# Moved transfers, stores on another queue and a rearranged end in an eight-core transformer layer

## What was changed

Bias additions of tiles 0 to 3 are issued within the first up-projection instead of ahead of it. The five weight loads for the next chunk go from the last slots of an up-projection to the down-projection; the loads of a chunk's first two head pairs go there too. Tiles 0 and 1 add their residual on VectorE from a load into two free tiles (as tiles 12 to 15 did) instead of by an accumulating load. ScalarE's queue issues the experts' stores, and ScalarE makes both output copies of the last expert. Spilled rows come back during expert 3 instead of 1. Gathers of the last stage are issued earlier, ten instead of eight in the first batch and the rest in one batch. The mean is no longer formed between sum and square; the square takes the sum with a scale of -D.

```diff
+DIRECT = (0, 1, *range(NT - 4, NT))
+B2_ADD = {(_first[t] + 5 if t >= 4 else up_slot(0, 24 + 2 * t)): t for t in range(NT)}
-NORM2 = [{_second[t] + (early if t < NT - 4 else late): t for t in range(NT)} for early, late in zip(_early, _late)]
+NORM2 = [{_second[t] + (late if t in DIRECT else early): t for t in range(NT)} for early, late in zip(_early, _late)]
...
+    elif _i % NP < 2:
+        LOAD_K[FFN0 + 64 * (_i // NP - 2) + 44 + _i % NP] = LOAD_V[FFN0 + 64 * (_i // NP - 2) + 46 + _i % NP] = _i
...
+LOAD_W2 = {(10 * p + 9 if p < 4 else up_slot(0, 6 * p - 20) if p < 8 else up_slot(0, 23 + p)): p for p in range(16)}
 TAKEN_LAST = LAST_VALUES[-1] + 2
 
 LOAD_W2 = {NU * p + 9 if p < 8 else up_slot(0, 6 * (p - 7)) if p < 12 else up_slot(0, 20 + p): p for p in range(16)}
...
+    def added(self, t):
+        i = DIRECT.index(t)
+        return (self.x0s[:, 8 + t, :] if t < 2 else self.xr[:, t % 2, :]), 16 * (i // 2 + 1), i
...
+            if e and u == 16 * e:
+                store(k, act, NST * e - 1)
...
+            if e == NE - 1:
+                act.wait_ge(k.expert_out, 2 * n + 2)
+                act.activation(k.osb[:, n % 3, 512:1024], k.pob[1][:], AF.Copy, bias=0.0, scale=1.0
+                               ).then_inc(k.out_right, 1)
+            if n > NST * e:
+                store(k, act, n - 1)
+    store(k, act, NST * NE - 1)
+
+def store(k, act, n):
+    act.wait_ge(k.out_left, n + 1)
+    act.wait_ge(k.out_right, n + 1)
+    act.dma_start(out=bass.AP(k.os.tensor, 128 * n * D, [[D, 128], [1, D]]), in_=k.osb[:, n % 3, :]
+                  ).then_inc(k.d_os[n % 3], 16)
...
# vector_experts: the last expert's copies and the sums between them
-        for n in range(NST * e, NST * e + NST):
-            if e == NE - 1:
-                vector_sum(k, v, row)
-                row += 1
...
+        if e < NE - 1:
+            for n in range(NST * e, NST * e + NST):
...
-            v.wait_ge(k.total, t + 1)
-            v.tensor_scalar_mul(k.stats[:, t, 0:1], k.stats[:, t, 0:1], -1.0 / D).then_inc(k.centred, 1)
...
# scalar_end
-            act.wait_ge(k.centred, t + 1)
-            act.activation(k.sq[:, t, :], k.u(t), AF.Square, bias=k.stats[:, t, 0:1], scale=1.0,
+            act.wait_ge(k.total, t + 1)
+            act.activation(k.sq[:, t, :], k.u(t), AF.Square, bias=k.stats[:, t, 0:1], scale=-float(D),
...
# gpsimd_front
-        if FFN0 < s <= FFN1 and (s - 1 - FFN0) % 64 < 32:
+        if FFN0 < s <= FFN1 and (s - 1 - FFN0) % 64 < (32 if s > up_slot(CH - 1, 0) else 32 - NW1):
...
+        if FFN0 <= s < FFN0 + 64 * (CH - 1) and 50 <= q < 50 + 2 * NW1 and q % 2 == 0:
+            g.wait_ge(k.upped, 32 * c + 32)
+            load_w1(k, g, 32 * c + 32 + (q - 50) // 2)
...
# gpsimd_experts and gpsimd_sums
-        if e == 1:
+        if e == 3:
             for t in range(SPILL):
...
-    for t in range(8):
+    for t in range(10):
         gather_last(k, g, t)
...
-        for t in range(min(t0 + 8, NT) if i else 8, min(t1 + 8, NT)):
-            gather_last(k, g, t)
+        if i == 0:
+            for t in range(10, NT):
+                gather_last(k, g, t)
...
-        if 1 <= i <= 15:
-            g.wait_ge(k.gated, 16 * (NE - 1) + i)
+        if 2 <= i <= 15:
+            g.wait_ge(k.gated, 16 * (NE - 1) + 2 * i // 3)
...
# sync_front
         if s == FFN0:
             sp.wait_ge(k.valued, NPRO)
-            for t in range(8, RT):
-                load_x(k, sp, t)
+            load_xr(k, sp, 0)
+            load_xr(k, sp, 1)
+        if s == up_slot(0, 31):
             sp.wait_ge(k.d_gc, 32)
...
-        if s == down_slot(0, 0, 0, 0):
+        if s == up_slot(0, 40):
             sp.wait_ge(k.zeroed, 1)
...
+        if t in DIRECT:
+            if t < 2:
+                sp.wait_ge(k.x_added, t + 1)
+                load_x(k, sp, t + 8)
...
# sync_experts
-        for n in range(NST * e, NST * e + NST):
-            sp.wait_ge(k.out_left, n + 1)
-            sp.wait_ge(k.out_right, n + 1)
-            sp.dma_start(out=bass.AP(k.os.tensor, 128 * n * D, [[D, 128], [1, D]]), in_=k.osb[:, n % 3, :]
-                         ).then_inc(k.d_os[n % 3], 16)
```

More of the change, by code:

```diff
@@ L128 @@
 LOAD_K, LOAD_V = {}, {}
-for _i in range(3, NPAIR):
-    LOAD_K[pair_slot(_i - 3) + 4 if _i < NPRO + 2 else pair_slot(_i - 2) + NU] = _i
 for _i in range(2, NPAIR):
-    LOAD_V[pair_slot(_i - 2) + 4 if _i < NPRO + 2 else LAST_VALUES[_i - 2] + 1] = _i
+    if _i < NPRO + 2:
+        if _i > 2:
+            LOAD_K[pair_slot(_i - 3) + 4] = _i
+        LOAD_V[pair_slot(_i - 2) + 4] = _i
+    elif _i % NP < 2:
+        LOAD_K[FFN0 + 64 * (_i // NP - 2) + 44 + _i % NP] = LOAD_V[FFN0 + 64 * (_i // NP - 2) + 46 + _i % NP] = _i
+    else:
+        LOAD_K[pair_slot(_i - 2) + NU] = _i
+        LOAD_V[LAST_VALUES[_i - 2] + 1] = _i
+LOAD_W2 = {(10 * p + 9 if p < 4 else up_slot(0, 6 * p - 20) if p < 8 else up_slot(0, 23 + p)): p for p in range(16)}
 TAKEN_LAST = LAST_VALUES[-1] + 2
@@ L401, in semaphores @@
         self.total = sem("total")
-        self.centred = sem("centred")
         self.done_odd = sem("done_odd")
@@ L823, in vector_norm2 @@
     t = XADD.get(s)
-    if t is not None and t >= NT - 4:
+    if t in DIRECT:
         x = k.x(t)
-        v.wait_ge(k.d_xr[t % 2], 16 * ((t - NT + 4) // 2 + 1))
+        xr, count, _ = k.added(t)
+        v.wait_ge(k.d_xr[t % 2], count)
         v.wait_ge(k.add2, t + 1)
-        v.tensor_add(x, x, k.xr[:, t % 2, :]).then_inc(k.x_added, 1)
+        v.tensor_add(x, x, xr).then_inc(k.x_added, 1)
     t = SUMS3.get(s)
@@ L831, in vector_norm2 @@
         x, b = k.x(t), k.bn6[:, 4 + t % 2, :]
-        if t < NT - 4:
-            v.wait_ge(k.d_xa[t % 2], 16 * (t // 2 + 1))
+        if t in DIRECT:
+            v.wait_ge(k.x_added, k.added(t)[2] + 1)
         else:
-            v.wait_ge(k.x_added, t - NT + 5)
+            v.wait_ge(k.d_xa[t % 2], 16 * (t // 2))
         v.bn_stats(b[:, 0:6], x[:, 0:512]).then_inc(k.sums3, 1)
@@ L943, in vector_experts @@
                 row += 1
-        for n in range(NST * e, NST * e + NST):
-            if e == NE - 1:
-                vector_sum(k, v, row)
-                row += 1
[L948 to L954, removed]
+        if e < NE - 1:
+            for n in range(NST * e, NST * e + NST):
+                v.wait_ge(k.expert_out, 2 * n + 2)
+                if n >= 3:
+                    v.wait_ge(k.d_os[n % 3], 16 * (n // 3))
+                v.tensor_copy(k.osb[:, n % 3, 512:1024], k.pob[1][:]).then_inc(k.out_right, 1)
     while row < 2 * NT:
@@ L986, in vector_finish @@
         x = k.u(t)
-        v.wait_ge(k.scale_step, 3 * group_of(t) + 3)
-        v.tensor_scalar(x, x, k.stats[:, t, 0:1], k.inv[:, t:t + 1], ALU.add, ALU.mult).then_inc(k.done_odd, 1)
+        v.wait_ge(k.scale_step, 4 * group_of(t) + 4)
+        v.tensor_scalar(x, x, k.inv[:, t:t + 1], k.shift[:, t:t + 1], ALU.mult, ALU.add).then_inc(k.done_odd, 1)
 GROUPS = ((0, 4), (4, 8), (8, 12), (12, 14), (14, 16))
@@ L1022, in scalar_finish @@
         x = k.u(t)
-        act.wait_ge(k.scale_step, 3 * group_of(t) + 3)
+        act.wait_ge(k.scale_step, 4 * group_of(t) + 4)
         act.activation(x, x, AF.Identity, bias=k.shift[:, t:t + 1], scale=k.inv[:, t:t + 1]).then_inc(k.done_even, 1)
@@ L1046, in gpsimd_front @@
             load_w1(k, g, (s - 44) // 2)
+        c, q = divmod(s - FFN0, 64)
+        if FFN0 <= s < FFN0 + 64 * (CH - 1) and 50 <= q < 50 + 2 * NW1 and q % 2 == 0:
+            g.wait_ge(k.upped, 32 * c + 32)
+            load_w1(k, g, 32 * c + 32 + (q - 50) // 2)
         if s == TAKEN_LAST:
@@ L1081, in gpsimd_front @@
         if s == _second[NT - 1] + _late[4] + 1:
-            g.wait_ge(k.x_added, 4)
+            g.wait_ge(k.x_added, len(DIRECT))
             load_block(k, g, 0, FC + 1)
-        t = CAST.get(s)
+        t = B2_ADD.get(s)
         if t is not None:
@@ L1107, in gpsimd_front @@
         t = XADD.get(s)
-        if t is not None and t < NT - 4:
+        if t is not None and t not in DIRECT:
             g.wait_ge(k.add2, t + 1)
@@ L1215, in gpsimd_scales @@
     g.wait_ge(k.squared, t1)
-    g.tensor_scalar(k.var4[:, 0:n], col(1), 1.0 / D, EPS, ALU.mult, ALU.add).then_inc(k.scale_step, 1)
-    g.wait_ge(k.scale_step, 3 * i + 1)
+    g.tensor_scalar(k.var4[:, 0:n], col(1), 1.0 / D ** 3, EPS, ALU.mult, ALU.add).then_inc(k.scale_step, 1)
+    g.tensor_scalar_mul(k.shift[:, t0:t1], col(0), -1.0 / D).then_inc(k.scale_step, 1)
+    g.wait_ge(k.scale_step, 4 * i + 1)
     g.tensor_tensor(k.inv[:, t0:t1], k.var4[:, 0:n], k.half[:, 0:n], ALU.pow).then_inc(k.scale_step, 1)
-    g.wait_ge(k.scale_step, 3 * i + 2)
-    g.wait_ge(k.centred, t1)
-    g.tensor_mul(k.shift[:, t0:t1], col(0), k.inv[:, t0:t1]).then_inc(k.scale_step, 1)
+    g.wait_ge(k.scale_step, 4 * i + 3)
+    g.tensor_mul(k.shift[:, t0:t1], k.shift[:, t0:t1], k.inv[:, t0:t1]).then_inc(k.scale_step, 1)
 def sync_front(k):
@@ L1270, in sync_front @@
         t = XADD.get(s - 1)
```

(12 more changed lines are left out.)

## The computation

```python
# _L0_attn_ref(x): 16 heads of 64, keys at most 256 positions away
p = softmax(where(valid, q @ k.T, -1e9));  attn = p @ v       # q = k = v = x
y = layernorm(x + attn) * g1 + c1
ff = maximum(y @ W1 + b1, 0) @ W2 + b2                        # W1 1024x4096, W2 4096x1024
att = layernorm(y + ff) * g2 + c2
# the layer
u = layernorm(x + att)
top2 of softmax(u @ Wg.T + bg), weights made to sum to 1
moe = sum over the two experts of weight * ((silu(gate) * up) @ w2e.T),  gate, up = split(u @ w1e.T)
return layernorm(u + moe)
```

## The kernel as it stood

| | us |
|---|---|
| median of 3 runs | 1288.99 (1280.69 to 1290.42) |
| profiled execution | 1272.87 |
| its span on the slowest core (core 6) | 1271.8 |
| TensorE matmuls busy | 1030.3 (81%) |
| VectorE, ScalarE, GpSimd busy | 494.6, 438.8, 336.8 |

### One profiled run, no edit

The page is one execution under the profiler, slowest core; times in us unless marked ns, Lnnn a source line. Parts: engine busy times, 40 slices in busy tenths (PEclk is TensorE's granted clock), DMA queues, the critical chain, the costliest instruction groups (busy, mean ns, idle before and its releaser), DMA issues.

```text
span 1271.8 us, 20077 instructions; the slowest of 8 cores (1256.0 to 1271.8 us)
## 1 busy us (share of the span) xinstructions
PE 1030.3 (81%) x6947; PEld 559.2 (44%) x7040; DVE 494.6 (39%) x1136; ACT 438.8 (35%) x581; POOL 336.8 (26%) x518
## 2 busy tenths in 40 slices
PE   4666879795789898898999529994999999999810
PEld 2342434342344444444444216561756657565400
DVE  2472221561446744357325622220222222224775
ACT  5774640153662366623440121120112112121126
POOL 2232321141432343333521221110101011004764
PEclk9886999897999999999999859996999999999965
DMA  9999999877995589937949169999989899842437
GB/s 183 189 163 206 159 160 239 244 129 137 177 181 92 123 157 164 155 64 154 162 98 184 45 150 170 191 216 170 158 170 171 176 172 169 169 78 91 137 88 280
DMA packets 114378, 200.95 MB, mean 158 GB/s; under 512 B 45500, under 2 KB 53820, under 8 KB 112224
## 3 DMA queue, kind: packets, MB, share of 16 engines
q0 software_dynamic: 59056, 143.84, 67.0%
q1 hardware_dynamic: 55216, 55.75, 14.9%
HBM read 262.86 MB, written 40.89 MB: 239 GB/s over the span
## 4 chain that ended last, share of the span: by engine, by line
PE 48%; DMA 21%; DVE 8%; issue 8%; SPq 5%; ACT 5%; POOL 4%; DVEq 0%; POOLq 0%; ACTq 0%
PE pr L485 12%; PE pg L594 9%; PE pu L594 9%; PE pr L501 8%; DMA w1s<-W1p 8%; PE pob L608 7%; SPq L1302 5%; DMA w2s<-W2p 3%; DMA x0s<-x 2%; PE ps L461 2%; ACT ep L646 2%; DMA os<-osb 2%; DMA og<-os,rowi 2%; PE pv L520 2%; DMA vtp<-x0v 2%
## 5 line engine op out<-in xcount | busy, mean ns | idle before, releaser
L485 PE MATMUL pr<-yt,w1s 128*128 128x512 bf16 x851 | 215.5, 396 | 37.4 <-DMA w1s<-W1p 21.4
L501 PE MATMUL pr<-w2s,h 128*128 128x512 bf16 x996 | 226.9, 381 | 9.7 <-DMA w2s<-W2p 8.0
L501 PEld LDWEIGHTS pr<-w2s,h 128*128 128x128 bf16 x1024 | 97.6, 98 | 123.8 <-issue 13.7
L485 PEld LDWEIGHTS pr<-yt,w1s 128*128 128x128 bf16 x888 | 81.4, 100 | 144.9 <-issue 69.8
L939 DVE TENSOR_TENSOR a<-sg,pu 128x320 bf16<-128x320 bf16 x128 | 62.4, 487 | 195.2 <-ACT sg L691 195.2
L691 ACT ACTIVATE sg<-pg 128x320 bf16<-128x320 f32 x128 | 56.0, 437 | 237.6 <-PE pu L594 232.4
L631 ACT ACTIVATE h<-pr,b1s 128x512 bf16<-128x512 f32 x128 | 87.8, 686 | 114.5 <-PE pr L485 114.4
L646 ACT ACTIVATE e<-ps,shiftc 128x1024 bf16<-128x1024 f32 x105 | 116.8, 1112 | 29.8 <-PE ps L461 28.8
L1141 POOL DMA_DIRECT2D w1s<-W1p x111 | 62.4, 567 | 171.3 <-PE pr L485 139.8
L748 DVE TENSOR_TENSOR e<-e,msk 128x512 bf16<-128x512 bf16 (+1 forms) x105 | 38.8, 370 | 163.6 <-ACT e L646 163.4
L608 PE MATMUL pob<-e2b,a 128*128 128x512 bf16 x312 | 72.7, 392 | 22.9 <-ACT osb L697 19.4
(11 more groups left out here) (137 smaller groups left out, 1237.5 us busy)
## 6 DMA issues: line engine op xcount, KB each, us to landing
w1s<-W1p POOLq DMA_DIRECT2D x111, 256.0 KB, 9.6
e1a<-w1tt POOLq DMA_DIRECT2D x32, 512.0 KB, 13.6
e1b<-w1tt POOLq DMA_DIRECT2D x32, 512.0 KB, 14.2
xs<-ub SPq DMA_DIRECT2D x4, 2560.0 KB, 40.2
os<-osb SPq DMA_DIRECT2D x40, 256.0 KB, 5.1
x0s<-x SPq DMA_DIRECT2D x16, 512.0 KB, 9.6
w2s<-W2p POOLq DMA_DIRECT2D x16, 512.0 KB, 19.1
x0s<-b POOLq DMA_DIRECT2D x16, 512.0 KB, 7.9
```

What stands on the lines that cost most here:

```text
L485: ins = pe.matmul(k.pr[q % 2][:], w1[:, 128 * kc:128 * kc + 128], k.yt[:, kc, :], start=(kc == 0), stop=(kc == FC - 1))
L501: ins = pe.matmul(k.pr[d % 2][:], k.h[:, jc, 128 * j:128 * j + 128], k.w2s[:, jc, 512 * nb:512 * nb + 512], start=(jc == 0), stop=(jc == 31))
```

## Expected

TensorE was taken to bound most of the kernel, so its waits counted: -19, about -10, 8 saved on weights and about -9 make -46; with 3 us given back, 1246 us, 1222 to 1270 in 8 cases of 10.

## Measured

New time over old: 1.0653, so slower.

The change made the kernel slower: 1389.13 us (median of 4 runs, 1364.92 to 1419.65) against 1285.88 us, ratio 1.0653 with a 95% interval of 1.0597 to 1.071. The profiled execution took 1367.55 us.

The account below looks back on a forecast made before the run.

Parts of the forecast that it names:

- the 3 us that the prediction gave back: Whole kernel: an allowance of 3 us of the gain, because moved transfers meet others after the first projection.
- Minus 19 us from stores on ScalarE's queue: Experts stage: with the stores on ScalarE's queue, TensorE's wait behind the output copy goes whole, -19 us.
- The wait of 18.9 us: TensorE behind ScalarE's output copy, whose stores stand on SyncE's queue behind expert 2's transposing load; predicted to go whole.
- The front: Stage before the experts: earlier residual loads about -10 us, moved bias additions and loads 8 us less weight waiting.
- the score-bank wait: TensorE's 15.1 us wait for a score bank, behind tile 0's spill and its buffer's reload; about -10 us.
- the weight waits: TensorE's 29.4 us for up- and down-projection weights; moving bias additions, pair loads and weight loads may save 8.
- The strongest rival: Bias additions delay the last second-weight loads, TensorE waits 20 to 30 us more: 1305 us; slower by over 1%: 0.04.
- The end: Last stage: TensorE busy 16.02 of 20 us beside the sums, ninth gather's 5.44 us in the chain; together about -9 us.
- every listed wait: TensorE's waits: 18.9 us output copy, 15.1 us score bank, 21.4 us up-projection weights, 8.0 us down-projection weights.

## Afterwards

### Why the prediction was wrong

**The main cause was a line that the prediction did not price.** The prediction was 1246 us, 43 less than the kernel before; the changed kernel took 1389.1, and by the ratio 6.5% more than before (6.0 to 7.1). The change also moves the return of six spilled tiles (3 MB) from expert 1 to expert 3. Undone alone, it takes the ratio to before from 1.0653 to 1.0027 (0.9978 to 1.0077; 1294.2 us); made alone in the kernel before, it costs 3.1% (2.5 to 3.6). The rest of the 6.5% appears only when the stores move to ScalarE's queue too: with the returns moved and the stores back on SyncE's queue the changed kernel took 1307.2 and 1311.2 us.

In the traces the loss is time that DMA packets take. Before, expert 2's transposing load (one load that brings an expert's 640 rows transposed) ran beside a full weight queue, in which the returning tiles stood, and a 256 B packet of it took 29 ns of an engine. After, on the slowest core, one took 334 ns: the core moved 45 GB/s instead of 215, and single TensorE waits reached 50.8 us. Ahead of most beginnings of this state the weight queue runs empty, the load runs alone at 18 ns a packet, and the next weight blocks meet it; that this order is the mechanism is argued from the records, and the kernel before has such fast stretches too.

With the returns issued in both experts, expert 1 was free of the state on all cores, so their absence there matters; but that kernel fell into the state after 1000 us on four cores and took 1385.9 us, so their presence in expert 3 can do as much harm. Which of the two costs more in the changed kernel, why the load stays in that state, and why some cores escape it in any one execution, stays open. The step that failed is the 3 us that the prediction gave back for all moved transfers: it looked for their collisions after the first projection only, and did not name the returns.

**"Minus 19 us from stores on ScalarE's queue": wrong in sign.** The wait of 18.9 us was rightly read as stores queued behind a transposing load of 62.71 us (they are expert 1's; the prediction says expert 0's, which by the program's order go ahead of that load). The step that failed is "this wait should go whole": the load was slow because it shared full DMA engines (94.1% of their time went to weights and returning tiles) one packet at a time, and it caught up only while TensorE stood still and no new weights were asked for: 2582 of its 5120 packets went between 880 and 885 us, at the end of the wait. With the stores on the other queue alone the kernel took 1309.9 us, 1.7% more (0.9 to 2.5); the wait came back as 24.6 to 30.8 us for expert 2's rows, which the same load brings, and 11 to 19 us in small store waits. The Trainium skill's page "DMA: Bandwidth & Descriptors" (section "Queues, rings and completion order") says that each engine takes its queues in turn, packet by packet; the trace agrees, with 839 packets of GpSimd's queue and 839 transposing ones in 20 us. The issuing order had been read as the limit, when the engines were.

**The front: mechanism right, size too large.** Earlier residual loads and moved weight loads were to gain 18 us, of which 10 from the score-bank wait and 8 from weights. On core 6 the score-bank wait fell by 15.5 us and the weight waits by 4.6 us; the front ended 10.0 us sooner (743.8 to 733.8, median of cores, one execution each). The strongest rival, 20 to 30 us more for the second weights behind the bias additions, did not come: that wait fell from 8.0 to 5.4 us.

**The end: nothing instead of 9 us.** Fewer gaps of TensorE beside the sums and earlier gathers were to gain 9 us. TensorE lost its gaps beside the sums (19.95 of 20 us busy, was 16.02), but the stretch from the last output matmul to the end stayed at 60.4 us (was 59.9). The last gathers are issued 4.8 us closer together, yet on GpSimd the first scale factors of the last normalization now stand behind ten of them instead of eight, and the second behind all sixteen instead of twelve: on the slowest core the end came 26.7 us after the last gather instead of 20.0.

**Sum.** With the returns where they were, the other parts together came to no measurable difference (1.0027) instead of -46 us. By the stages of one execution of each (medians of cores) the front ended 5.8 us sooner, the experts took 20.0 us more (481.5 against 461.5) and the end 1.6 more; the two executions (1292.1 and 1272.9 us) are of different sessions, and in the session of the 1292.1 us the kernel before itself took 1278.3 to 1295.5, so these differences are rough and do not add up to the ratio. The chances, 0.88 for faster, counted every listed wait as removable and no unlisted move as dangerous.

### What to carry to other kernels

Where the DMA engines are as full as here (94.1% for one queue), a transfer that is off the critical path still sets what its neighbours meet; price every moved transfer at the place that it leaves as well as where it goes. A wait that a queue's order causes is worth what remains when the order is gone and the engines are still full; look at the DMA share in the same stretch first. If a new trace shows a share over 100% with a low GB/s, look for the queue whose few bytes take it.

### What was not expected of the hardware

A transposing load's packet of 256 B took 18 ns alone and about 30 ns in turn with weight packets. Of those over 200 ns the median was 345 ns in expert 2's load on core 6 of the changed kernel, where a weight packet's median was 322 ns; from 920 to 936 us, beside weight packets with a median of 624 ns, it was 646 ns. This looks as if the load's packets waited for one another across engines, each time for one that is busy with a weight packet; this is a reading of the records and was not tried by itself.

On the slowest core expert 2's load of 1.31 MB (640 x 1024 x 2 B) occupied its queue for 94.27 us, about 14 GB/s. The Trainium skill's page "Advanced Engine Details and Errata" (section "X-Bar Transpose (TRN2)") calls transposing loads on this chip as fast as ordinary ones; beside the weight traffic the trace does not agree.
